# Second expert stage: down products of the later blocks in three bf16 passes instead of fp32

### Which function is being tuned?

```python
logits = t @ gate_w.T + gate_b
top_val, top_idx = jax.lax.top_k(logits, TOPK)
score = jax.nn.softmax(top_val, axis=-1)
cw = jnp.zeros((T, E), t.dtype).at[jnp.arange(T)[:, None], top_idx].add(score)
out = jnp.zeros_like(t)
for e in range(E):
    he = jax.nn.gelu(t @ w1[e].T + b1[e], approximate=False)
    ye = he @ w2[e].T + b2[e]
    out = out + cw[:, e:e + 1] * ye
```

### What does the change do?

For the blocks w >= 4 of the second stage (w = 4 to 12, nine in the code), the down products are made in three bf16 passes: high part of the activations by high and by low part of the weights, and low part of the activations by the high part of the weights. The low part of `hid` is subtracted in place by VectorE after Gelu, ahead of the other VectorE work of the round; the low part of the 1152 columns of down weights is subtracted in place by GpSimd. GpSimd's work on a set may begin one block earlier than before. In the first stage the subtraction of the last dense set moves ahead of two calls that are empty for that set.

```diff
--- before.py
+++ after.py
@@ -894,7 +894,16 @@
 
     def halved(self, w):
 
-        return self.gated and self.dense(w) and w > 0
+        return w >= 4 if not self.gated else self.dense(w) and w > 0
+
+    def nth_halved(self, n):
+
+        w, _ = self.steps[n]
+        return sum(1 for x, _ in self.steps[0:n] if self.halved(x)) if self.halved(w) else None
+
+    def halved_sets(self, w):
+
+        return sum(1 for x in range(w + 1) if self.halved(x))
 
     def ready_block(self, n):
 
@@ -1333,6 +1342,7 @@
         h_ready = k.sem(ctx, tag + "h_ready")
         hf_ready = k.sem(ctx, tag + "hf_ready")
         hi_ready = k.sem(ctx, tag + "hi_ready")
+        lo_ready = k.sem(ctx, tag + "lo_ready")
         down_mm = k.sem(ctx, tag + "down_mm")
         h_added = k.sem(ctx, tag + "h_added")
         tile_mm = k.sem(ctx, tag + "tile_mm")
@@ -1353,6 +1363,9 @@
 
         def halves(n):
 
+            if not gated:
+                words = hid[:, n % NB, :, :].rearrange("p a n -> p (a n)").bitcast(BF16)
+                return words[:, 1::2], words[:, 0::2]
             both = hid[:, n % NB, 0, :].bitcast(BF16)
             return both[:, 0:GT], both[:, GT:2 * GT]
 
@@ -1411,7 +1424,7 @@
                     po.tensor_tensor(k.H[:, :], k.H[:, :], src[:, :], ALU.add).then_inc(added, 1)
                 for w in range(low_from, plan.n_sets):
                     choose(w + AHEAD)
-                    after(po, h_ready, plan.starts(w - 2) if w >= 3 else 0)
+                    after(po, h_ready, plan.starts(w - (2 if gated else 3)) if w >= (3 if gated else 4) else 0)
                     eb.low(po, w)
                 po.wait_ge(router.slot_ready, 1)
                 for i in range(2):
@@ -1482,8 +1495,11 @@
                     pe.wait_ge(h_ready, n + 1)
                     r = n % NB
 
-                    if plan.halved(w) and s == 0:
-                        pe.wait_ge(eb.down_low, 1)
+                    if plan.halved(w):
+                        if s == 0:
+                            pe.wait_ge(eb.down_low, plan.halved_sets(w))
+                        if not gated:
+                            pe.wait_ge(lo_ready, plan.nth_halved(n) + 1)
 
                     def weight(c):
                         at = slice(eb.down_at + c * D, eb.down_at + (c + 1) * D)
@@ -1525,7 +1541,15 @@
                             t = slice(i * CAP, (i + 1) * CAP)
                             begin = s == 0 and part == 0 and i == 0
                             end = s == plan.per_block - 1 and part == NP - 1 and i == 2
-                            ins = pe.matmul(to, hid[:, r, part, t], weight(c), start=begin, stop=end)
+                            if not plan.halved(w):
+                                ins = pe.matmul(to, hid[:, r, part, t], weight(c), start=begin, stop=end)
+                                continue
+                            hi, lo = halves(n)
+                            t = slice((3 * part + i) * CAP, (3 * part + i + 1) * CAP)
+                            at = slice(eb.down_at + c * D, eb.down_at + (c + 1) * D)
+                            pe.matmul(to, hi[:, t], eb.high(w, at), start=begin, stop=False)
+                            pe.matmul(to, hi[:, t], eb.rest_of(w, at), start=False, stop=False)
+                            ins = pe.matmul(to, lo[:, t], eb.high(w, at), start=False, stop=end)
                     ins.then_inc(down_mm, 1)
 
                 def turn_hots(i):
@@ -1623,7 +1647,7 @@
                         after(act, h_ready, n - 1)
                         act.activation(sg[:, n % 2, 0:wide], k.PS[:, a, 0:wide], ACT.Silu).then_inc(act_ready, 1)
                         if plan.halved(w):
-                            act.wait_ge(hf_ready, s + 1)
+                            act.wait_ge(hf_ready, plan.nth_halved(n) + 1)
                             after(act, down_mm, n - NB + 1)
                             act.activation(halves(n)[0], k.PS[:, b, 0:wide], ACT.Copy).then_inc(hi_ready, 1)
                     else:
@@ -1753,13 +1777,17 @@
                         else:
                             after(v, down_mm, n - NB + 1)
                             v.tensor_tensor(hid[:, n % NB, 0, 0:wide], sg[:, n % 2, 0:wide], k.PS[:, b, 0:wide], ALU.mult).then_inc(h_ready, 1)
+                    if plan.halved(w) and gated:
+                        v.wait_ge(hi_ready, plan.nth_halved(n) + 1)
+                        hi, lo = halves(n)
+                        v.tensor_tensor(lo, k.PS[:, b, 0:wide], hi, ALU.subtract).then_inc(h_ready, 1)
+                    elif plan.halved(w):
+                        v.wait_ge(h_ready, n + 1)
+                        hi, lo = halves(n)
+                        v.tensor_tensor(lo, hid[:, n % NB, :, :].rearrange("p a n -> p (a n)"), hi, ALU.subtract).then_inc(lo_ready, 1)
                     if w > 0 and s == 0:
                         hots(w + 1)
                     routing(w, s)
-                    if plan.halved(w):
-                        v.wait_ge(hi_ready, s + 1)
-                        hi, lo = halves(n)
-                        v.tensor_tensor(lo, k.PS[:, b, 0:wide], hi, ALU.subtract).then_inc(h_ready, 1)
                     if n == plan.per_dense + 1:
                         for j in range(TPG):
                             add(0, j)
```

### What did one profiled run look like?

One profiled execution on the slowest core, in us unless ns is written; L12 is line 12 of the kernel. 1 busy time (PEld: TensorE's weight loads), 2 busy tenths in 40 slices (PEclk: granted clock), 3 DMA queues, 4 the chain that ended last, 5 costly groups with the idle time before them and its releaser, 6 DMA issues. The chain is left out here.

```text
span 419.3 us, 9294 instructions; the slowest of 8 cores (413.8 to 419.3 us)
## 1 busy us (share of the span) xinstructions
PE 381.0 (91%) x3535; PEld 302.2 (72%) x3535; DVE 268.6 (64%) x626; ACT 231.6 (55%) x583; POOL 164.5 (39%) x133
## 2 busy tenths in 40 slices
PE   0748999899999999999999999999899998999995
PEld 0635688568998889867665656569867967889994
DVE  3578875663764653146779999959568476954413
ACT  1565565526555456233689686755255554866740
POOL 4000450236588787243129121330014414576451
PEclk9986999899999999999999999999999999999998
DMA  7930999995888883011403000000079920287011
GB/s 172 234 96 3 311 318 330 331 331 204 302 268 297 323 281 117 19 31 40 149 0 78 1 2 0 2 0 2 0 176 318 344 96 0 70 268 273 27 40 54
DMA packets 14863, 61.89 MB, mean 148 GB/s; under 512 B 4059, under 2 KB 8348, under 8 KB 10596
## 3 DMA queue, kind: packets, MB, share of 16 engines
q1 hardware_dynamic: 11764, 45.23, 34.1%
q0 software_dynamic: 2784, 15.92, 11.3%
q10 hardware_dynamic: 272, 0.16, 0.1%
HBM read 58.95 MB, written 2.29 MB: 146 GB/s over the span
## 5 line engine op out<-in xcount | busy, mean ns | idle before, releaser
L973 POOL TENSOR_TENSOR ex_f<-ex_f 128x768 bf16<-128x768 f32 (+3 forms) x57 | 95.9, 1707 | 52.2 <-DMA ex_f<-ex_w_dram 20.8
L1528 PE MATMUL PS<-ex_f,ex_hid 128*124 128x192 f32 x300 | 57.7, 336 | 0.0
L1528 PEld LDWEIGHTS PS<-ex_f,ex_hid 128*124 128x124 f32 x300 | 47.7, 186 | 3.6 <-issue 1.0
L1755 DVE TENSOR_TENSOR ex_hid<-ex_sg,PS 128x372 f32<-128x372 f32 x32 | 17.3, 540 | 43.4 <-ACT ex_sg L1624 43.2
L1624 ACT ACTIVATE ex_sg<-PS 128x372 f32<-128x372 f32 x38 | 18.3, 481 | 39.2 <-PE PS L1476 39.2
L1464 PE MATMUL PS<-ex_xg,ex_f 128*128 128x124 bf16 x228 | 39.6, 217 | 0.0
L1465 PE MATMUL PS<-ex_xg,ex_f 128*128 128x124 bf16 x228 | 39.6, 219 | 0.0
L1466 PE MATMUL PS<-ex_xg,ex_f 128*128 128x124 bf16 x228 | 39.4, 215 | 0.0
L62 PE MATMUL PS<-ident 128*128 128x256 bf16 x203 | 27.4, 281 | 3.7 <-PEq L541 1.7
L552 POOL MEMSET at_qT<- 64x372 f32 x2 | 0.8, 403 | 67.3 <-issue 67.3
L1607 ACT ACTIVATE ex_xg<-PS 64x124 bf16<-64x124 f32 x100 | 26.6, 266 | 0.9
(11 more groups left out here) (391 smaller groups left out, 973.5 us busy)
## 6 DMA issues: line engine op xcount, KB each, us to landing
ex_f<-ex_w_dram SPq DMA_DIRECT2D x10, 1728.0 KB, 14.5
ex_f<-ex_w_dram SPq DMA_DIRECT2D x8, 1155.0 KB, 22.1
mm_wr<-mm_wr_dram SPq DMA_DIRECT2D x1, 2304.0 KB, 39.7
mm_wr<-emb_dram SPq DMA_DIRECT2D x6, 352.0 KB, 13.2
mm_wi<-mm_wi_dram SPq DMA_DIRECT2D x2, 1024.0 KB, 43.8
ex_returned<-ex_y SPq DMA_DIRECT2D x21, 93.0 KB
mm_wo<-mm_wo_dram SPq DMA_DIRECT2D x1, 1728.0 KB, 43.8
mm_wg<-mm_wg_dram SPq DMA_DIRECT2D x2, 768.0 KB, 32.1
```

Source lines behind the costliest of these rows:

```text
L973: return e.tensor_tensor(self.rest_of(w, cols), self.f[:, w % self.slots, cols], self.high(w, cols), ALU.subtract)
L1528: ins = pe.matmul(to, hid[:, r, part, t], weight(c), start=begin, stop=end)
L1755: v.tensor_tensor(hid[:, n % NB, 0, 0:wide], sg[:, n % 2, 0:wide], k.PS[:, b, 0:wide], ALU.mult).then_inc(h_ready, 1)
```

### How fast was the old version?

| | us |
|---|---|
| time, median of 3 runs | 423.97 (422.75 to 425.25) |
| the profiled execution's own time | 421.71 |
| its span on the slowest core | 419.3 |
| PE busy in the span | 381.0 (91%) |
| VectorE (DVE) busy | 268.6 (64%) |
| ScalarE (ACT) busy | 231.6 (55%) |
| GpSimd (POOL) busy | 164.5 (39%) |

### Did it help?

Slower: a run takes 7.5% more time than it did.

The changed kernel takes 455.65 us (median, 454.29 to 461.73) against 423.36 us in the same comparison: a ratio of 1.0745, 95% interval 1.0679 to 1.081. That is 32 us slower, where 10 were predicted. Some executions of these kernels run some per cent longer, with a lower granted clock on part of the cores; every ratio here leaves them out, and where a traced execution was one of them it is read on a core that kept its clock.

A forecast was written before the change was run, and what follows sets the result against it. The prediction took TensorE to set the pace before the change, and gathers waiting for VectorE's hot after it: 424 + 10 + 3 - 2, about 434.5 us. It said 434 us, 8 times in 10 between 429 and 438.5 us.

The forecast's parts named there:

- What bounds the stage: Second expert stage before the change: TensorE sets the pace, a round being 4.24 us, a little later about 4.5 us.
- The gain of the bf16 passes: Down products of the nine blocks w = 4 to 12: 0.5 to 0.6 us less each, 5 us at most.
- VectorE's order: Second stage: gather must follow Gelu, subtraction and hot; seven gathers, rounds 5 to 11, late by 7 x 1.4 = 10 us.
- GpSimd beside VectorE: Second stage: GpSimd's subtractions slow the hot, adding 0.3 to 0.6 us in most rounds, some 3 us.
- The prediction's own terms: Whole kernel: 424 us before, plus 10 for late gathers, plus 3 for GpSimd, minus 2 for the last down products.
- The last blocks: End of the second stage: the last four down products keep their 0.5 us gain each, 2 us back.

### Why was the prediction wrong?

**The main cause.** VectorE instructions with two operands in SBUF stand still while GpSimd's weight subtractions run back to back, at worst until the whole run is over, and the change gives GpSimd nearly twice as much of this work and lets it run in longer rows. A subtraction that takes 0.99 us alone took 8.59 us beside a row of nine GpSimd subtractions that lasted 12.85 us, and TensorE, which needs VectorE's one-hot matrix for its next gather, waited 8.6 us for it. With the low parts of the down weights left out (one of the three products is then missing, but TensorE does as many passes), the kernel took 437.04 us in place of 455.65: some 18 of the 32 us. With all the work kept and only a pause of GpSimd after each subtraction, it took 443.6 to 444.1 us, and the longest VectorE instruction on any core 2.80 us.

The Trainium skill, page "SBUF — State Buffer", section "Who interferes with whom", states that VectorE's second port pair is GpSimd's only one, and that a VectorE instruction with two SBUF inputs contends with a GpSimd instruction that reads SBUF, the later one blocking fully. The traces agree with it on who is held: products and subtractions with both inputs in SBUF, down to 24 columns, while copies out of PSUM kept their 0.35 us. On how long, they go further than the one instruction that the page speaks of: up to twelve GpSimd instructions, 17.1 us. On which of the two is held they agree only in part. Where a VectorE subtraction started at 417.51 and GpSimd's at 417.55, VectorE took its 1.04 us and GpSimd's took 2.28 us, 0.8 more than usual. But, as far as GpSimd's recorded starts can be trusted to a few tenths, the record of the VectorE instruction held for 17.75 us starts 0.23 us before GpSimd's row, and those of the holds of 7.67 and 4.83 us start 0.61 and 0.45 us before it.

**What bounds the stage.** The prediction had TensorE setting the pace before the change, with rounds of 4.24 to 4.5 us. Right, though three of the rounds took 4.74 to 4.76 us. After the change VectorE set it.

**The gain of the bf16 passes.** Predicted 0.5 to 0.6 us for each block. In the kernel with VectorE's subtraction behind the one-hot matrices, no low parts of down weights and GpSimd's old start, rounds without a long hold are 0.4 us shorter. The prediction took 2.12 us, the length of a row, for the fp32 products; from their start to the next gather they hold TensorE 1.95 us (368.08 to 370.03). The 18 passes take 1.6 us from start to start where 1.5 was estimated. That 1.5 does not follow from the row of 0.66 us that was named, which would give 2.0; it follows from the 0.49 us between the start of those nine matmuls and the next product.

**VectorE's order.** The prediction said that the hot of the next gather would have to follow Gelu and the subtraction, and that seven gathers would be 1.4 us late each, 10 us in all. The sequence is in the chain, piece for piece. In rounds with no hold it costs 1.0 us (5.51 against 4.50). Putting the subtraction behind the hots gave 9.6 us back where GpSimd's extra work was left out (437.04 to 427.41), but at most 3 where it was kept (455.65 to 452.87), since the holds then fell on other VectorE work. Right in kind, but 1.4 us stood for each round where 1.0 was measured. That 9.6 lies near 10 is partly luck: it is counted against rounds that already have the shorter products (5.51 to 4.11 us, 1.4 each), and the 10 us were meant against the kernel before.

**GpSimd beside VectorE: the step that failed.** The prediction took "the hot took 0.90 instead of 0.54 us" as the rate of the slowdown, put 0.3 to 0.6 us in most rounds, some 3 us in all. It is no rate. The 0.90 us was a short wait for the end of a GpSimd instruction; with more of them in a row the wait can have the length of the row. The extra work was under-sized too: not half again as much for each set but nearly twice, 4.3 us of subtractions in place of about 2.3. The trace of before had the signs: among VectorE's small products some of 24 or 30 columns took 2.2 and 2.6 us, each beside a pair of GpSimd subtractions, where the same operation takes 0.2 us otherwise. On core 0, which was not the slowest, a copy of 0.55 us even took 5.04, beside four of them (VectorE, then GpSimd):

```profile
376.18 5.04 DVE L1701 TENSOR_TENSOR mm_wr<-ex_rt_hot,ex_rt_late 124x372 f32<-124x372 bf16 x1
```

```profile
376.36 4.45 POOL L973 TENSOR_TENSOR ex_f<-ex_f 128x768 bf16<-128x768 f32 x4
```

In the chain of the changed kernel the held subtractions exceed 0.99 us by 2.2, 1.9 and 7.6 us and one hot by 1.3. Before the gather of round 4, where routing work was held, another 5.5 us went, of which 1.9 are a set of fp32 down products at a low clock. That leaves 16.6 us of holds where 3 stood.

**What the prediction left out: the clock.** TensorE had its full clock in this stage before, and 0.50 from 380 to 390 us after, with gaps of 3 to 9 us ahead of the gathers. At the low clock, gather and up products took 3.98, 3.66 and 4.01 us in the chain, against 2.26 in a round at full clock, and two sets of fp32 down products 4.13 and 3.86 in place of 1.95. That is an estimated 9 us, worked out from those rows: 1.7 + 1.4 + 1.75 + 2.2 + 1.9. It came with the gaps: in the kernel with the subtraction behind the one-hot matrices, no low parts of down weights and the old start, where no hold passed 3.27 us, the granted clock did not fall to 0.50 between the first and the last gather of the stage on any core.

**The sum.** 16.6 us of holds, 9 of clock and six rounds of 1.0 us of order make 31.6 us, against 32 measured. The clock's share was not run by itself. (The prediction's own terms, 424 + 10 + 3 - 2, make 435 us, where it said 434.5.)

**The last blocks.** The prediction gave back 2 us for the four last down products. With VectorE's subtraction behind the one-hot matrices, no low parts of down weights and GpSimd's old start, the stretch behind the last gather was 1.5 us longer than before, not 2 shorter: it ends with the stores of the block results and their gather back, which VectorE's subtraction delays by 0.6 us. So even there the kernel only came level, ratio 1.0016 (0.9974 to 1.0058), and this with one of the three products left out.

**The earlier start of GpSimd** was not priced in the prediction. Taken back alone it gave 454.17 us, nothing that matters; taken back with the subtraction behind the one-hot matrices and no low parts of down weights it gave 0.8%, as it broke up a run of three sets that had held one hot for 7.67 us.

### What carries over to other kernels?

Work for GpSimd that reads SBUF is not free just because GpSimd is idle: count how many of its instructions can stand in a row, and ask which VectorE instruction with two SBUF inputs would be caught behind them, and for how long TensorE can do without its result. If one VectorE instruction in the trace is five times as long as its neighbours of the same shape, look at GpSimd's timeline at its end before taking a mean as its price. A gain of 0.4 us per round on the engine that bounds is spent at once when a 1 us step is put ahead of what that engine waits for next.

### What did the runs show of the hardware that was not expected?

- A hold of VectorE can last over a row of GpSimd instructions: 8.59 us beside nine, 17.75 us beside twelve, 7.67 us beside six. It need not: beside the last set a hot of 1.80 us ended inside the row. Semaphore waits of GpSimd that are already met do not break the row; waiting for its own last instruction does, and then the longest VectorE instruction on any core was 2.80 us.
- That pause costs GpSimd: four sets took 21.1 us in place of 17.1, with VectorE now getting its turns in between.
- In fp32 a down product of 192 columns held TensorE 0.33 us from start to start, its three bf16 passes 0.26 us: a fifth less, for which two subtractions have to be paid.
